# A layer of graph mixing and a mixture of experts: squares on TensorE, experts cut in the order of need and partly beside the first tiles, one half of each late pair by GpSimd

## The chip, the core and the metric

One core of a Trainium2 chip runs the whole program. The metric is the device time of one execution in microseconds. Below, PE is TensorE, DVE is VectorE, ACT is ScalarE, POOL is GpSimd and SP is SyncE.

## What is computed

8192 tokens of 256 values (x is 64 x 128 x 256) go through two residual stages. The second is a mixture of eight experts with the two best for each token.

```python
def reference(x, adj, gnn_w, gnn_b, Wg, bg, W1, W3, W2):
    a = adj * d[:, None] * d[None, :]             # d = rsqrt(adj.sum(1))
    x = x + einsum('nm,bmo->bno', a, layernorm(x) @ gnn_w) + gnn_b
    t = layernorm(x)
    logits = t @ Wg + bg
    top_vals, top_idx = top_k(logits, 2)
    gate_w = zeros.at[token, top_idx].add(softmax(top_vals))
    for e in range(8):                            # W1, W3: 256x512, W2: 512x256
        y += gate_w[:, e] * ((silu(t @ W1[e]) * (t @ W3[e])) @ W2[e])
    return x + y
```

## The kernel before

**Numbers in two halves.** The products of the experts run in 16-bit floats, each operand as a high and a low half: three products (high x high, high x low, low x high) give nearly the precision of 32 bits. The weights are scaled first by a power of two that is worked out from the largest sum of their squares. So every piece of weights (128 x 1024 values; an expert has three: w1, w3, w2) has to be *squared* (L683, on ACT, in bf16) and summed (`sum_squares`, L1273, on PE), and later *cut*: the high half by ACT (`cut_weights`, L697), the low half by DVE (`low_weights`, L963), or for one piece of each pair of experts (the w2 of the second) by POOL in two passes, a scaling (L520) and a subtraction (L526).

**Where the halves lie.** The tile `weights` has nine slots for eight experts. The raw weights of expert e lie in slot e + 1; its halves are written into slot e, where the raw weights of the expert before lay. So an expert's cut waits for the low halves of the one before, and the order is that of the numbers.

**Groups.** Phase 1 goes over 16 groups of 512 tokens, each of four rows of 128: statistics and normalising (DVE, ACT L602), `z` (PE L1203, two banks), its copy `zt` (ACT L641), `gnn` (PE L1218, L1220), the residual with statistics (DVE L843), the second normalising (ACT L659), the high parts of the rows (ACT L670) and the low parts (POOL L481). The rows are turned (PE L1233), taken from the bank half by ACT (L649) and half by DVE (L862), and multiplied with the router (PE L1251). `route` picks two experts (DVE), `picks_before` counts tokens ahead (PE), `places` gives each token its row in a region of the expert (DVE), and `scatter` writes the rows there: eight indirect DMAs of POOL (L509). There are two row buffers, so that the high parts of group n wait for the scatter of group n - 2.

**The lead.** Steps 0 to 5 (`lead_step` on each engine) have groups alone, because the first tiles need four groups of tokens and the weights. Squares stand in steps 1 to 4, the scales at the end of step 4, and the cut of all eight experts in steps 4 and 5 (`CUT_IN`). SP issues a pair's weights behind the x of group n + 2, in the order of steps. After step 5 DVE makes the early table (`early_table`: which expert and rows the first nine tiles take, from the counts of four groups) and routes group 4.

**Tiles.** A tile is 256 rows of one expert: SP loads it transposed (L387), PE makes the up products (L1337, 48), ACT the silu (L620) and high halves (L610), DVE the product (L1082) and low halves (L1068), PE the down products of the tile before (L1309, 24), DVE scales them (`scale_y`, L1105), and POOL adds them into the output (`add`, L545, two indirect DMAs). Steps 6 to 15 have a group and two tiles each, here called *a* and *b*: products of the group (z, gnn), tile a, down products, turned rows and router of the group before (`finish`), tile b, down products. In a step POOL has the low parts, the add of the last tile of the step before, a scatter, and the add of tile a. The last 51 tiles follow without groups. In step 8 a middle table is made for the next tiles. There are 71 tiles in all.

## Time and profile before

| | us |
|---|---|
| median of three runs (853.17 to 859.49) | 856.5 |
| the profiled execution | 856.92 |
| its span, first to last instruction | 855.0 |
| PE busy | 741.9 |
| DVE busy | 542.7 |
| ACT busy | 437.9 |
| POOL busy | 425.8 |
| first up product of a tile | 161.32 |

The span is what the trace covers; the 1.9 us beside it lie around the first and the last instruction. Busy times are shares of the whole; which engine is the bound has to be read stage by stage.

### The profile page before, as it was taken

The page shows a single profiled execution, that of the slowest core. Times are in us where ns is not written, and L with a number is a line of the kernel's source. Part 1 is how long each engine was busy: PE and PEld are TensorE (multiplying, and loading weights), DVE is VectorE, ACT ScalarE, POOL GpSimd, SP SyncE. Part 2 cuts the span into 40 slices and gives each one's busy share as a digit, 9 for nine tenths or more (in the row PEclk, how much of TensorE's full clock was granted, in tenths as well). Part 3 has the DMA queues.
Part 4 walks back from the last instruction along what each step waited for, and adds up shares of the span by engine and source line. Part 5 has one row for each costly group of instructions (what it writes and reads, how often), then busy time and mean ns, then how long its engine had stood idle before and what let it go on. Part 6 is the DMA issues. An engine that isn't in the chain of part 4 may idle for free. (4 is left out here: it accounts for less than half of the span.)

```text
span 855.0 us, 22863 instructions
## 1 busy us (share of the span) xinstructions
PE 741.9 (87%) x6457; PEld 631.4 (74%) x6462; DVE 542.7 (63%) x1911; ACT 437.9 (51%) x1027; POOL 425.8 (50%) x431
## 2 busy tenths in 40 slices
PE   5687352698989999999887999999999999999991
PEld 4455142586778888788776888888888888888881
DVE  4555586775777778877664566556656655665561
ACT  3768856374657666667632444344434434443430
POOL 2156556276668666667664444344334434433442
PEclk9799655898999999999989999999999999999997
DMA  7984302355555456545446554554455445445532
GB/s 237 316 288 138 100 9 92 88 156 85 114 138 140 111 117 127 126 115 126 94 97 142 76 72 55 72 75 64 60 75 74 55 71 75 62 63 75 74 44 31
DMA packets 149676, 88.28 MB, mean 103 GB/s; under 512 B 100209, under 2 KB 141298, under 8 KB 149618
## 3 DMA queue, kind: packets, MB, share of 16 engines
q1 hardware_dynamic: 122866, 51.08, 25.6%
q0 software_dynamic: 26752, 36.46, 23.7%
q8 instruction: 32, 0.52, 0.3%
q14 instruction: 26, 0.21, 0.1%
HBM read 21.89 MB, written 47.00 MB: 81 GB/s over the span
## 5 line engine op out<-in xcount | busy, mean ns | idle before, releaser
L1337 PE MATMUL bank<-xt,weights 128*128 128x256 f16 x3408 | 391.8, 275 | 4.4 <-DVE shared L1082 4.4
L1337 PEld LDWEIGHTS bank<-xt,weights 128*128 x3408 | 334.6, 99 | 47.9 <-issue 5.3
L545 POOL DMA_INDIRECT out_dram<-y,target x142 | 222.0, 1564 | 283.7 <-DVE y L1105 241.5
L620 ACT ACTIVATE silu<-bank,silu_scale 128x256 f32<-128x256 f32 x284 | 133.9, 472 | 196.6 <-PE bank L1337 175.5
L1309 PE MATMUL bank<-weights,shared 128*128 x1704 | 197.7, 273 | 0.9 <-DVE shared L1068 0.3
L1309 PEld LDWEIGHTS bank<-weights,shared 128*128 128x128 f16 x1704 | 165.8, 98 | 22.6 <-issue 3.2
L610 ACT CAST shared<-shared 128x256 f16<-128x256 f32 x284 | 113.4, 399 | 92.0 <-DVE shared L1082 91.7
L509 POOL DMA_INDIRECT routed<-rows,slot_index x128 | 127.2, 993 | 48.8 <-issue 48.8
L1082 DVE SCALAR_TENSOR_TENSOR shared<-bank,up_scale,silu 128x256 f32<-128x256 f32 x284 | 131.7, 481 | 24.6 <-ACT silu L620 21.5
L1068 DVE TENSOR_TENSOR shared<-shared 128x256 f16<-128x256 f32 x284 | 132.9, 468 | 15.8 <-ACT shared L610 2.5
L1062 DVE CAST target<-staged 128x2 uint32<-128x2 int32 x71 | 12.2, 172 | 147.2 <-DMA out_dram<-y,target 147.2
L1220 PE MATMUL bank<-gw_sb,zt 128*128 128x256 f32 x256 | 81.3, 445 | 0.0
L481 POOL TENSOR_TENSOR rows<-xn,rows 128x256 f16<-128x256 f32 x64 | 46.9, 948 | 67.0 <-ACT rows L670 67.0
L1105 DVE TENSOR_SCALAR y<-bank,gate 128x256 f32<-128x256 f32 x142 | 62.1, 479 | 8.7 <-PE bank L1309 8.7
L1220 PEld LDWEIGHTS bank<-gw_sb,zt 128*128 128x128 f32 x256 | 48.2, 209 | 13.4 <-issue 2.2
L843 DVE TENSOR_TENSOR h<-bank,xg 128x256 f32<-128x256 f32 x64 | 26.5, 418 | 41.4 <-PE bank L1220 41.4
L1218 PE MATMUL bank<-bias,ones 3*128 3x256 bf16 x64 | 18.7, 292 | 39.2 <-ACT zt L641 36.4
L1203 PE MATMUL bank<-adj_t,xn 128*128 128x128 f32 x256 | 43.0, 308 | 3.5 <-ACT xn L602 3.5
L1203 PEld LDWEIGHTS bank<-adj_t,xn 128*128 128x128 f32 x256 | 40.7, 220 | 6.1 <-issue 3.6
L1218 PEld LDWEIGHTS bank<-bias,ones 3*128 3x128 bf16 x64 | 5.9, 92 | 52.7 <-ACT zt L641 38.2
L641 ACT COPY zt<-bank 128x256 f32<-128x256 f32 x64 | 22.8, 366 | 38.7 <-PE bank L1203 38.1
L659 ACT ACTIVATE xn<-h,shift,inv_std 128x256 f32<-128x256 f32 x64 | 35.3, 592 | 5.5 <-DVE shift L833 5.5
(143 smaller groups left out, 574.0 us busy)
## 6 DMA issues: line engine op xcount, KB each, us to landing
weights<-in_L_ffn_W_dram SPq DMA_DIRECT2D x24, 512.0 KB, 7.7
xg<-in_x_dram SPq DMA_DIRECT2D x16, 512.0 KB, 5.1
out_dram<-h SPq DMA_DIRECT2D x16, 512.0 KB, 3.3
out_dram<-y,target POOLq DMA_INDIRECT x142
routed<-pad_rows SPq DMA_DIRECT2D x8, 264.0 KB
routed<-rows,slot_index POOLq DMA_INDIRECT x128
xt<-routed SPq DMA_TRANSPOSE x71, 3.8
xr<-routed SPq DMA_DIRECT2D x71, 8.0 KB
```

The costliest lines, as they stand in the source:

```text
L481: nc.gpsimd.tensor_tensor(rows16[:, par, t, D:2 * D], xn2[:, par, t, :], rows16[:, par, t, 0:D], ALU.subtract).then_inc(low_ready, 1)
L509: pool.indirect_dma_start(routed, bass.IndirectOffsetOnAxis(ap=slot_index[:, par, k, t:t + 1], axis=0), rows[:, par, t, :], None).then_inc ...
L545: pool.indirect_dma_start(out, bass.IndirectOffsetOnAxis(ap=target[:, par, c:c + 1], axis=0), y[:, par, c, :], None, compute_op=ALU.add).t ...
L610: nc.scalar.copy(hh[:, par, 0, hc, :], hid[:, hc, :]).then_inc(hid_high, 1)
L620: nc.scalar.activation(silu[:, hc % 2, :], bank[hc][:, 0:TILE], ACT.Silu, scale=silu_scale[:, 0:1]).then_inc(silu_ready, 1)
L1068: nc.vector.tensor_tensor(hh[:, par, 1, hc, :], hid[:, hc, :], hh[:, par, 0, hc, :], ALU.subtract).then_inc(hid_low, 1)
L1082: nc.vector.scalar_tensor_tensor(hid[:, hc, :], bank[hc][:, TILE:2 * TILE], up_scale[:, 0:1], silu[:, hc % 2, :], ALU.mult, ALU.mult).then ...
L1105: scaled = nc.vector.tensor_scalar(y[:, par, c, :], y_bank(i, par, c), gate[:, par, c:c + 1], None, ALU.mult)
L1203: mm = nc.tensor.matmul(bank[t % 2][:, c * P:(c + 1) * P], xn[:, par, t, c * P:(c + 1) * P], adj_t[:, :], start=True, stop=True)
L1220: mm = nc.tensor.matmul(o, zt[:, t % 2, c * P:(c + 1) * P], gw_sb[:, c, :], start=False, stop=(c == KC - 1))
L1309: mm = nc.tensor.matmul(y_bank(i, par, c), hh[:, par, a, hc, c * P:(c + 1) * P], halves[:, bass.ds(w + ((4 + b) * PIECE + hc * D), D)], st ...
L1337: mm = nc.tensor.matmul(bank[hc][:, side * TILE:(side + 1) * TILE], halves[:, bass.ds(w + ((2 * side + a) * PIECE + k * HID + hc * P), P)] ...
```

## The change

1. **Squares.** PE squares the weights itself: it multiplies blocks of 128 columns of their upper 16 bits (`tops`, a bf16 view with a stride of two) with themselves, 48 products for each pair, in steps 1 to 4. The diagonal of the sum is then cut out by DVE and summed by one product. ACT has no squares and PE no `sum_squares`.
2. **Loads.** x of groups 2 and 3 go to a buffer of their own and are issued at the start, between the first two pairs of weights; each later pair comes a step sooner.
3. **Order of the experts.** `cut_order` and `lying` (DVE, in the early table, now inside step 5) work out at run time in which order the first tiles need the experts, and where each comes to lie. There are ten slots. The cut reads its addresses with `value_load`, two for each piece.
4. **When they are cut.** In step 5 only the first pair, all six low halves by DVE. The others are cut in steps 6 to 9: pieces 0 and 1 behind tile b of the step before, pieces 2 to 5 ahead of tile a; the low half of piece 5 by POOL. PE waits, ahead of tile i, for the low halves of the i-th expert of the order.
5. **The lead.** PE and ACT take the first z products and copies of the next group inside the step before; `gnn` has four banks there; the early table comes ahead of the residuals of group 5.

```diff
@@ constants
-    SQUARES, CUTS = 4, 4
-    CUT_IN = {SQUARES: (0, 1), SQUARES + 1: (2, 3)}
-    DVE_PIECES = 5
+    PAIRS = E // PAIR
+    FREE = 2
+    LEAD_GNN = (2, 3, 5, 6)
+        def cut_behind(n):
+            return n - LEAD if n - LEAD < PAIRS else None
+        def cut_beside(n):
+            return n - (LEAD + 1) if 0 < n - (LEAD + 1) < PAIRS else None
+        def lows_by_dve(k, j):
+            return k * 3 + j + 1 - max(0, k // PAIR - 1)
@@ sync
+            load_ahead(2, 0)
+            load_weights(1)
+            load_ahead(3, 1)
@@ gpsimd
             def low_weights(q):
-                e = q * PAIR + 1
+                k = q * PAIR + 1
+                pool.wait_ge(order_ready, 1)
+                to = pool.value_load(cut_to[0:1, k:k + 1], ...)
+                source = pool.value_load(cut_from[0:1, k:k + 1], ...)
                 pool.wait_ge(w_high, (q + 1) * 3 * PAIR)
...
                         add(i - 1, 1 - tile_par)
+                    if cut_beside(n):
+                        low_weights(cut_beside(n))
                     scatter(n - 1, 1 - par)
@@ scalar, step with tiles
                         take_z(n, 3)
+                    if cut_beside(n):
+                        high_weights(cut_beside(n), (2, 3))
                     if not is_first(n, LEAD + 2):
                         normalise2(n - 1, 1 - par, range(2))
...
+                    if cut_beside(n):
+                        high_weights(cut_beside(n), (4, 5))
                     load_silu(n - (LEAD + 1))
...
+                    if cut_behind(n):
+                        high_weights(cut_behind(n), (0, 1))
@@ vector
+            def last_lead_step(n, par):
+                largest()
+                route(n - 2, par)
+                scales()
+                places(n - 2, par)
+                early_table()
+                residual(n, par, range(0, 2))
+                low_weights(0, (0, 1))
+                statistics1(n + 1, 1 - par)
+                residual(n, par, range(2, G))
+                take_rows(n - 1)
+                low_weights(0, (2, 3))
+                inverse(n + 1, 0, std1_ready, norm1_ready)
+                low_weights(0, (4, 5))
+                inverse(n, 1, std2_ready, norm2_ready)
...
                         inverse(n + 1, 0, std1_ready, norm1_ready)
+                    if cut_beside(n):
+                        low_weights(cut_beside(n), (2, 3, 4))
                     tile(*early(n, par, 0), before_y=lambda: take_rows(n - 1))
                     route(n - 1, 1 - par)
                     tile(*early(n, par, 1), midway=lambda: places(n - 1, 1 - par))
+                    if cut_behind(n):
+                        low_weights(cut_behind(n), (0, 1))
@@ tensor
+            def square_weights(q):
+                pe.wait_ge(w_loaded[q], 48 * PAIR)
...
+                for e in range(q * PAIR, (q + 1) * PAIR):
+                    for b in range(SLOT // P):
+                        at = (e + FREE) * SLOT + b * P
+                        mm = nc.tensor.matmul(bank[SUM][:, b % 4 * P:(b % 4 + 1) * P], tops[:, at:at + P],
+                                              tops[:, at:at + P], start=False, ...)
...
                 pe.wait_ge(xt_loaded[par], (i - par) * 8 + 16)
+                if is_first(i, EARLY):
+                    k = min(i, E - 1)
+                    pe.wait_ge(w_low, lows_by_dve(k, 1 if k % PAIR and k > PAIR else 2))
+                    if k % PAIR and k > PAIR:
+                        pe.wait_ge(w_low_pool, k // PAIR)
...
-                        pe.wait_ge(w_low, DVE_PIECES * (CUTS + 1))
-                        pe.wait_ge(w_low_pool, CUTS)
```

POOL's queue, in before, from the low parts of step 7 (L481) through the add of tile 1 (L545), the note and scatter of group 6 (L493 to L509) to the add of tile 2:

```order
L481 TENSOR_TENSOR rows<-xn,rows 128x256 x4
L545 DMA out_dram<-y,target 8448x256 x2
L493 TENSOR_TENSOR rows<-top 128x4
L494 COPY rows<-token 128x4
L495 CAST rows<-top_index 128x4
L499 TENSOR_SCALAR token<-token 128x4
L509 DMA routed<-rows,slot_index 67840x264 x8
L545 DMA out_dram<-y,target 8448x256 x2
```

The same place now (L525 low parts, L590 adds, L553 the scatter, L561 and L562 the loads of the addresses):

```order
L525 TENSOR_TENSOR rows<-xn,rows 128x256 x4
L590 DMA out_dram<-y,target 8448x256 x2
L561 TENSOR_LOAD cut_to
L561 ISA x2
L562 TENSOR_LOAD cut_from
L562 ISA x2
L567 ISA
L567 TENSOR_TENSOR weights<-weights,w_scale 128x1024
L572 ISA
L572 TENSOR_TENSOR weights<-weights 128x1024
L537 TENSOR_TENSOR rows<-top 128x4
```

The two passes of the late half stand between the add of tile 1 and the scatter of group 6.

ACT's queue at the end of the lead, in before, from the root of the scale at the end of step 4 (L741) to the copies of z in step 5 (L641); L697 are high halves:

```order
L741 ACTIVATE norm<-norm 128x1
L697 ACTIVATE weights<-weights,w_scale 128x1024 x4
L659 ACTIVATE xn<-h,shift,inv_std 128x256 x4
L697 ACTIVATE weights<-weights,w_scale 128x1024 x8
L641 COPY zt<-bank 128x256 x2
```

Now, from the same root (L747), which opens step 5, to the first high half of the cut (L732):

```order
L747 ACTIVATE norm<-norm 128x1
L715 CAST rows<-xn 128x256 x2
L686 COPY zt<-bank 128x256
L715 CAST rows<-xn 128x256 x2
L686 COPY zt<-bank 128x256
L694 COPY rows_t<-bank 128x1024
L730 TENSOR_LOAD cut_to
L730 ISA x2
L731 TENSOR_LOAD cut_from
L731 ISA x2
L732 ISA
L732 ACTIVATE weights<-weights,w_scale 128x1024
```

Twelve high halves stood between the root and the next copy of z; now the copies of group 5 come ahead of the first one.

DVE's queue now, ahead of tile a in step 7 (L858 and L859 are the last of the statistics, L1116 the first instruction of the tile); in before L1049 follows the statistics directly:

```order
L858 RECIPROCAL inv_std<-std 128x4
L859 SCALAR_TENSOR_TENSOR shift<-mean_var,inv_std 128x4
L989 TENSOR_LOAD cut_to
L989 ISA x2
L990 TENSOR_LOAD cut_from
L990 ISA x2
L992 ISA x2
L992 SCALAR_TENSOR_TENSOR weights<-weights,w_scale 128x1024
L989 TENSOR_LOAD cut_to
```

Three such pieces stand there, the third low half of the expert of tile a and two of the expert of tile b.

## Rows read from the trace of the kernel before

**Rows 1.** 100 to 155 us: busy PE, PEld, DVE, ACT, POOL; PEclk, DMA, GB/s.
```profile
100.00:155.00 55.00, 19.70 (x100) 15.06 (x100) 41.86 (x92) 31.29 (x46) 30.05 (x24) 0.58 0.12 39
```

**Rows 2.** The same view, steps 7, 8 and 9, from z to z.
```profile
178.87:210.08 31.21, 27.33 (x228) 22.51 (x227) 18.33 (x76) 17.43 (x40) 20.98 (x27) 0.89 0.54 119
210.08:236.28 26.20, 24.93 (x228) 20.81 (x227) 19.07 (x76) 17.30 (x40) 17.90 (x21) 1.00 0.61 130
236.28:263.40 27.12, 24.76 (x229) 20.98 (x226) 22.28 (x97) 17.23 (x40) 17.52 (x21) 1.00 0.52 117
```

**Rows 3.** Timeline, TensorE before the first tile (start, us, engine, line, what, idle before).
```profile
146.53 0.39 PE L1218 MATMUL bank<-bias,ones 3*128 3x256 bf16 x1 [9.33 <-ACT zt L641]
...
155.95 0.19 PE L1259 MATMUL bank<-picks,before 128*128 128x32 bf16 x1 [4.46 <-DVE picks L887]
...
161.32 1.06 PE L1337 MATMUL bank<-xt,weights 128*128 128x256 f16 x4
```

**Rows 4.** The tile `weights`, the cut's instructions (shortest/median/longest ns).
```profile
L697 ACT ACTIVATE weights<-weights,w_scale x24: 1131/1133/1150, 94.9 to 145.1; 128x1024 f16<-128x1024 f32 x24
L963 DVE SCALAR_TENSOR_TENSOR weights<-weights,w_scale x20: 1252/1280/3136, 96.0 to 145.5; 128x1024 f16<-128x1024 f32 x20
L520 POOL TENSOR_TENSOR weights<-weights,w_scale x4: 1894/2127/2170, 103.4 to 146.4; 128x1024 f32<-128x1024 f32 x4
L526 POOL TENSOR_TENSOR weights<-weights x4: 2123/2503/2881, 105.4 to 148.7; 128x1024 f16<-128x1024 f32 x4
```

**Rows 5.** Timeline of the lead, the scatters and what frees the row buffers.
```profile
39.90 1.41 DVE L824 BATCH_NORM_STATS2 stats<-xg 128x6 f32<-128x256 f32 x4 [3.27 <-DMA xg<-in_x_dram]
...
49.41 1.11 POOL L509 DMA_INDIRECT routed<-rows,slot_index  x1 [0.87 <-issue]
...
68.96 1.05 POOL L509 DMA_INDIRECT routed<-rows,slot_index  x1 [0.97 <-issue]
...
81.37 0.71 ACT L670 CAST rows<-xn 128x256 f16<-128x256 f32 x2 [4.01 <-DMA routed<-rows,slot_index]
...
86.39 1.05 POOL L509 DMA_INDIRECT routed<-rows,slot_index  x1 [0.57 <-issue]
```

**Rows 6.** Timeline, the early table on VectorE beside GpSimd, and SyncE behind it.
```profile
146.40 2.16 POOL L520 TENSOR_TENSOR weights<-weights,w_scale 128x1024 f32<-128x1024 f32 x1 [4.48 <-ACT weights L697]
...
147.07 1.52 DVE L1005 TENSOR_SCALAR count_i<-count 128x8 int32<-128x8 f32 x1
...
148.74 2.12 POOL L526 TENSOR_TENSOR weights<-weights 128x1024 f16<-128x1024 f32 x1 [0.18 <-POOL weights L520]
...
148.83 2.06 DVE L1008 CAST whole<-count_i 128x8 f32<-128x8 int32 x1
...
152.95 0.17 DVE L995 TENSOR_SCALAR tile_weights<-tile_expert 128x9 int32<-128x9 f32 x1
...
154.05 1.36 SPq L387 DMA_TRANSPOSE xt<-routed  x1
```

**Rows 7.** Timeline, step 7 (first row) and step 8: tile a, tile b, the add.
```profile
199.97 4.90 PE L1337 MATMUL bank<-xt,weights 128*128 128x256 f16 x24
...
217.06 5.40 PE L1337 MATMUL bank<-xt,weights 128*128 128x256 f16 x48
...
220.25 0.86 DVE L1082 SCALAR_TENSOR_TENSOR shared<-bank,up_scale,silu 128x256 f32<-128x256 f32 x2
...
226.73 0.69 DVE L862 COPY rows_t<-bank 128x1024 f16<-128x1024 f16 x1
...
227.34 0.87 DVE L1105 TENSOR_SCALAR y<-bank,gate 128x256 f32<-128x256 f32 x2
...
227.79 2.78 PE L1337 MATMUL bank<-xt,weights 128*128 128x256 f16 x24
...
229.03 1.57 POOL L545 DMA_INDIRECT out_dram<-y,target  x1 [4.36 <-DVE y L1105]
...
230.91 1.56 POOL L545 DMA_INDIRECT out_dram<-y,target  x1 [0.30 <-issue]
```

More of the change, by code:

```diff
@@ L218, in build @@
         bias_moved = sem("bias_moved")
-        x_loaded = [sem(f"x_loaded{i}") for i in range(2)]
-        w_loaded = [sem(f"w_loaded{i}") for i in range(SQUARES)]
+        x_loaded = [sem(f"x_loaded{i}") for i in range(4)]
+        w_loaded = [sem(f"w_loaded{i}") for i in range(PAIRS)]
         h1_stored = [sem(f"h1_stored{i}") for i in range(2)]
@@ L305, in phase1_steps @@
         def phase1_steps(step, between, recount):
-            for n in range(SQUARES):
-                step(n, n % 2, "squares")
-            step(SQUARES, SQUARES % 2, "scales")
-            for n in range(SQUARES + 1, LEAD + 1):
-                step(n, n % 2, "cut")
+            for n in range(LEAD + 1):
+                step(n, n % 2, "lead")
             between()
@@ L450, in _ @@
             nc.gpsimd.memset(rows[:, :, :, D:ROW], 0.0)
+            for k in range(FREE):
+                nc.gpsimd.memset(slots[:, k:k + 1], float(k * 2 * SLOT))
+            nc.gpsimd.memset(next_at[:, E - 1:E], 0.0)
             steps.link(nc.gpsimd.memset(pad_rows[:, :, :], 0.0))
@@ L571, in step @@
                     scatter(n - 2, par)
-                for q in CUT_IN.get(n, ()):
-                    low_weights(q)
             def stored(groups):
@@ L727, in lead_step @@
                 take_z(n, 3)
-                square("scales", (0, 1), (0, 2), (1, 0), (1, 1), (1, 2))
-                square("squares", (0, 0))
-                if kind == "cut":
-                    cut(0, 4, 5)
-                normalise1(n + 1, 1 - par)
+                if not last:
+                    normalise1(n + 1, 1 - par)
                 if not is_first(n):
                     take_rows(n - 1, 0)
+                if last:
+                    high_weights(0, (0, 1, 2))
+                    root(n + 1, 0, stats1_ready, std1_ready)
+                    high_weights(0, (3, 4, 5))
+                    normalise1(n + 1, 1 - par)
+                else:
+                    take_z(n + 1, 0)
+                    take_z(n + 1, 1)
                 root(n, 1, stats2_ready, std2_ready)
@@ L1400, in step, with lead_step @@
                 else:
[L1401 to L1413 removed]
+                    lead_step(n, par)
+            def lead_step(n, par):
+                if n == LEAD:
+                    sum_diagonal()
+                gnn(n, 0)
+                z(n, par, 2)
+                gnn(n, 1)
+                z(n, par, 3)
+                gnn(n, 2)
+                if not is_first(n):
+                    turn_rows(n - 1, 1 - par, 0)
+                if not is_first(n, 2):
+                    picks_before(n - 2, par)
+                if n == LEAD:
+                    pe.wait_ge(sum_taken, 1)
+                    counts(ROUTED, SUM)
+                gnn(n, 3)
+                if 1 <= n <= PAIRS:
+                    square_weights(n - 1)
+                if not is_first(n):
+                    turn_rows(n - 1, 1 - par, 1)
+                    router(n - 1, 0)
+                if n < LEAD:
+                    z(n + 1, 1 - par, 0)
+                if not is_first(n):
+                    router(n - 1, 1)
+                if n < LEAD:
+                    z(n + 1, 1 - par, 1)
+            z(0, 0, 0)
+            z(0, 0, 1)
+            phase1_steps(step, lambda: None, lambda: counts(COUNTED, TURN))
             tiles_after(pe, tile, {MID - 1: lambda: pe.wait_ge(tiles_ready, 3)})
```

279 lines of the change are left out of this document (151 added, 128 removed).

## The prediction

> **What bounds the kernel now.** I read the busy time by stage first. From 100 to 155 us TensorE works 19.7 of 55 us, at a granted clock of 0.58 [rows 1]: this stage is bound by the cut of the weights. In the steps with two tiles each (called 7, 8, 9 here; the steps before 6 are the lead) TensorE works 24.9 of 26.2 us [rows 2]: there it is the bound, and whatever keeps it from starting a tile is paid in full. Step 7 is 5 us longer already, from a stall of its own. The timeline at the end of the lead shows TensorE idle 9.3 us until ScalarE, busy with the cut, copies zt, then 4.5 us until VectorE has routed group 4; the first tile starts at 161.32 [rows 3]. Each instruction of the cut: ScalarE 1.13 us, VectorE 1.28, GpSimd 2.13 and 2.50 for its two passes [rows 4]. Before has 24, 20 and 4 pairs of these, all ahead of the first tile.
>
> **The change, part by part.**
>
> *The lead gets shorter.* The squares leave ScalarE for TensorE; loads go out earlier; in the lead only the first pair of experts is cut. What sets the pace then is the circle of the row buffers: a scatter of eight DMAs, its landing, the high parts of the group two later, the low parts, the next scatter. Its period is 17.4 us at 69 to 86 us, and 19.6 one earlier [rows 5]. The change leaves this circle alone. Only its beginning moves: before, VectorE waited until 39.90 for the third x, whose load stood behind weights. I put the first scatter at 45 us against 49.41. Three periods of 17.4 later the fourth begins at 97.5 and has landed 12.4 us after (68.96 to 81.37 in rows 5), at 110.
>
> The counts of that group come to VectorE some 1 us before its scatter, at 96.5. The table took from 147.07 to 153.12 plus 0.8 us for its last four operations, but 3.2 us of that was GpSimd: two small operations took 1.52 and 2.06 us and ended as GpSimd's passes ended (148.56, 150.86) [rows 6]. Without that it is some 4 us. The 18 added operations (order, places of the weights) cost 0.24 us each as their neighbours do (eleven within 2.2 us, rows 6): 4.3 us. So the table ends at 105, and no pass of GpSimd is near it. The Trainium skill (SBUF — State Buffer, "Who interferes with whom") says that casts and tensor-scalar operations of VectorE in their faster modes and GpSimd instructions take one port pair in turn, each for a whole instruction. The trace agrees; were the 3.2 us something else, the first tile would come 3 us later.
>
> Behind the table VectorE has residuals and statistics of two groups (taken as 5 us, a quarter of its 19.1 in a whole step [rows 2]), six low halves (6 x 1.28 = 7.7) and a wait of 1 us for ScalarE. Each piece now reads two register values from memory, on the engine that works on it. The trace has no such load on ScalarE or VectorE. It costs nothing if the sequencer runs ahead of a piece of over 1 us; it can't cost more than SyncE's way from the table's last write (153.12) to its first transposing load (154.05), 0.9 us for each load [rows 6], 1.8 a piece. I take 0.3 a piece, near the low end because the pieces are long: 1.8. Then ScalarE normalises (four instructions of a quarter of a piece's elements each, taken as 2.1 us, two pieces), copies zt, and TensorE runs the products of group 6: 14.8 us before, less the 4.5 us of waiting for the routes, which are ready now, so 10.3 [rows 3]. 105 + 5 + 7.7 + 1 + 1.8 + 2.1 + 10.3 = 133, less some 2 for transposes and copies that overlap: first tile at 131. **Term 1: -30 us.** Bounds: periods of 19.6 and loads uncovered put it at 145 (-16); no load cost and an earlier first scatter at 125 (-36).
>
> The squares on TensorE: 48 products of 128 columns for each pair of experts; the nearest row has 256 columns and 0.116 us each (2.78 / 24, rows 7), so at most 5.6 us if the strided operand costs nothing of its own; they fall in the 12 us while scatters go out and land, and cost nothing. At half clock they would be 11 and the period might grow by up to 2 us: inside the bounds.
>
> *The steps with late halves get longer.* Steps 7, 8, 9 each cut a pair of experts now: 6 ScalarE pieces, 5 VectorE pieces, one GpSimd half of two passes. I take step 8 and count from its z (210.08) [rows 2, 7].
> - Tile a started at 6.98 (217.06). Now TensorE waits ahead of it for the third low half. VectorE was free for it at 10.17 (220.25). The two halves behind the tile before (3.2 us with loads) delay it by 1.6, since it waited for products there. Then one half: 1.6. So tile a starts at 13.4.
> - The two other low halves put VectorE at 16.6 instead of 10.2 for its first product; some slack is taken up, and its copy of the turned rows, which ended at 17.34 (227.42), ends at 23.0: +5.7.
> - Tile b started 0.4 after that copy. Now it waits for the half that GpSimd makes, and GpSimd's queue has it behind the add of the tile before, which waits for y. In the trace y ends 0.8 after the copy, the add starts 0.8 later and its two DMAs take 3.4 (229.03 to 232.47). Then a load, 0.3, and the passes, 2.13 + 0.18 + 2.50 = 4.8. Tile b starts 10.2 after the copy instead of 0.4: +9.8.
> - After such idling TensorE starts at half speed: in step 7 of before, after its stall, half a tile took 4.90 us against 2.78 [rows 7], with 0.89 granted over the step [rows 2]. +2.1.
>
> Sum: 5.7 + 9.8 + 2.1 = 17.6 a step, 52.8 for three. Step 9 also has the middle table, with the two halves behind tile b, ahead of its residuals: +2. Of this before already pays 5.0 in step 7 (31.21 against 26.20, the same half clock and a wait for the low parts) and 0.9 in step 9. **Term 2: +49 us.** Bounds: the 8.2 us of add and passes is firm for three tiles; with no clock loss and the copy only 3.3 later the term is 3 x 13.1 + 2 - 6 = 35; with half clock in tile a too (+3 a step) and loads uncovered (+4 a step) it is 70. GpSimd's scatter comes behind the passes, but it needs the places that are worked out inside tile b, so it isn't late for that. From step 10 on nothing differs, TensorE is the bound, and the difference stays.
>
> Sum: the profiled execution took 856.92 us, 0.4 above the median of the three runs, 856.5. 856.9 - 30 + 49 = **876 us**.
>
> **The rivals.**
> 1. *The late halves are covered: faster.* ScalarE is idle for 9 and VectorE for 7 us of a step [rows 2]. If both cut in their gaps, so that tile a is no later, and the add finds y early enough that tile b waits only for the two passes (4.8, + 2.1 of clock), a step costs 7 us: 21 - 6 = 15, and the time is 856.9 - 30 + 15 = 842. It decides below 11.3 us a step (3 x 11.3 + 2 - 6 = 30). Against it: the order puts the pieces between a product's needs, and the add stands ahead of the passes.
> 2. *The two terms cancel.* A lead of -34 with 36 lost, at the ends where loads and clock cost nothing: 859.
> 3. *Register loads cost what SyncE's row allows.* Lead: six pieces of each engine, +7; each step +6: 876 + 7 + 18 = 901. The Trainium skill (DMA: Bandwidth & Descriptors, "Latency and other measured facts") gives a floor of about 0.6 us for such a load; by that figure, an estimate from that page, two of them would be 1.2 us a piece and the time about 892. No row here shows how much of it is covered; the SyncE row holds one load and more, and is its ceiling.
> 4. *The lead isn't shortened,* because the DMA queue rather than the row buffers sets it: -12 in place of -30, 894. Against it: in the 55 us after 100 the queues moved 39 GB/s, so there is room ahead of the first tile [rows 1].
>
> **How the numbers follow.** The forecast has 0.55 (own range 865 to 888), rival 1 0.13, rival 2 0.17, rivals 3 and 4 together 0.15. What a measurement of this kernel can tell from no change is about 1%, 8.6 us. Faster by more: rival 1, 0.13. Within: rival 2, 0.17. Slower by more: the rest, 0.70. The range goes from 855 to 897: it holds the forecast's, most of rival 2 and half of 3 and 4, and leaves out rival 1.
>
> **What would show it right or wrong.** The first up product at 131 us (rivals 3, 4: after 138). Between 60 and 110 us scatters every 17 to 18 us. In steps 7, 8, 9: 43 to 45 us from z to z, with TensorE idle 4 us ahead of tile a for a VectorE half, and some 9 us ahead of tile b for GpSimd's second pass, which follows two adds. Steps from 10 on no longer than step 8 of before. If tile b starts within 3 us of the router's products, term 2 is wrong; if ScalarE's pieces follow at over 1.5 us, the loads aren't covered; if the clock stays at 1.0 over the waits, 6 us of term 2 go.

## The result, and the profile after

| | before | after |
|---|---|---|
| median, us | 857.81 (853.17 to 859.49, 4 runs) | 894.58 (891.69 to 895.92, 4 runs) |
| profiled span, us | 855.0 | 891.8 |
| granted clock, whole span | 0.937 | 0.924 |
| first up product of a tile | 161.32 | 135.13 |

The ratio is 1.044, with a 95% interval of 1.041 to 1.048: slower by 37 us, where the prediction had 19 us. The time lies inside the wide range (855 to 897) and outside the forecast's own (865 to 888). The sign and the two opposed terms came out as forecast; the size of the second did not, and the cause of most of that is a cost that the forecast had put too low, the register loads.

The lead first. VectorE has the table done some 48 us earlier than before (its `tile_weights` at 104.89 against 152.95 [rows 6]), and with none of the long small operations that stood there; then come residuals and the first low halves. This is the timeline of the kernel after; the first column is the start, the second the duration, and the bracket the idle time before it and what ended it:

```profile
44.61 1.11 POOL L553 DMA_INDIRECT routed<-rows,slot_index  x1 [2.17 <-issue]
...
64.58 1.05 POOL L553 DMA_INDIRECT routed<-rows,slot_index  x1 [2.29 <-issue]
...
82.18 1.05 POOL L553 DMA_INDIRECT routed<-rows,slot_index  x1 [2.29 <-issue]
...
98.27 0.17 DVE L1038 TENSOR_SCALAR count_i<-count 128x8 int32<-128x8 f32 x1
...
98.82 1.05 POOL L553 DMA_INDIRECT routed<-rows,slot_index  x1 [1.35 <-issue]
...
105.68 0.17 DVE L1054 TENSOR_TENSOR first<-first,expert_tmp 128x8 f32<-128x8 f32 x1
...
108.42 1.28 DVE L992 SCALAR_TENSOR_TENSOR weights<-weights,w_scale  x1 [1.45 <-issue]
110.05 1.28 DVE L992 SCALAR_TENSOR_TENSOR weights<-weights,w_scale  x1 [0.34 <-issue]
...
117.41 1.28 DVE L992 SCALAR_TENSOR_TENSOR weights<-weights,w_scale  x1 [1.50 <-ACT weights L732]
118.91 1.28 DVE L992 SCALAR_TENSOR_TENSOR weights<-weights,w_scale  x1 [0.22 <-ACT weights L732]
...
121.82 1.28 DVE L992 SCALAR_TENSOR_TENSOR weights<-weights,w_scale  x1 [1.34 <-issue]
...
127.32 0.39 PE L1302 MATMUL bank<-bias,ones 3*128 3x256 bf16 x1 [4.08 <-ACT zt L686]
...
135.13 5.40 PE L1436 MATMUL bank<-xt,weights 128*128 128x256 f16 x48
```

Scatters begin at 44.6, 64.6, 82.2 and 98.8. The first operation on the counts that took 1.52 us beside GpSimd [rows 6] takes 0.17 here. The point to look at is the bracket ahead of the *first* low half of each group of two: 1.3 to 1.5 us, where the second has 0.2 to 0.3.

The late steps 7, 8, 9 and then 10, from z to z, in the view by windows (length, then busy PE, PEld, DVE, ACT, POOL, then PEclk, DMA, GB/s). They answer to [rows 2]:

```profile
153.87:199.37 45.50, 27.57 (x227) 22.33 (x226) 24.58 (x81) 24.03 (x47) 25.37 (x28) 0.81 0.33 79
199.37:246.57 47.20, 29.31 (x228) 23.23 (x227) 24.79 (x81) 23.90 (x47) 22.00 (x23) 0.78 0.32 70
246.57:298.04 51.47, 30.20 (x228) 23.76 (x226) 29.51 (x104) 24.04 (x46) 21.92 (x23) 0.80 0.27 62
298.04:323.44 25.40, 24.68 (x229) 21.02 (x228) 19.42 (x76) 17.32 (x40) 17.62 (x21) 1.00 0.56 132
```

144.17 us for three steps against 84.53, +59.6; step 10 shows the tile steps whole again. Step 8 in the timeline, from z at 199.37 (it answers to [rows 7]):

```profile
210.38 0.16 DVE L859 SCALAR_TENSOR_TENSOR shift<-mean_var,inv_std 128x4 f32<-128x4 f32 x1
213.18 1.28 DVE L992 SCALAR_TENSOR_TENSOR weights<-weights,w_scale  x1 [2.63 <-ACT weights L732]
214.66 8.04 PE L1436 MATMUL bank<-xt,weights 128*128 128x256 f16 x48 [6.75 <-issue]
214.72 1.28 DVE L992 SCALAR_TENSOR_TENSOR weights<-weights,w_scale  x1 [0.26 <-issue]
216.22 1.28 DVE L992 SCALAR_TENSOR_TENSOR weights<-weights,w_scale  x1 [0.22 <-issue]
...
226.26 0.69 DVE L888 COPY rows_t<-bank 128x1024 f16<-128x1024 f16 x1 [0.97 <-PE bank L1316]
226.86 0.87 DVE L1172 TENSOR_SCALAR y<-bank,gate 128x256 f32<-128x256 f32 x2
228.56 1.56 POOL L590 DMA_INDIRECT out_dram<-y,target  x1 [4.39 <-DVE y L1172]
230.42 1.55 POOL L590 DMA_INDIRECT out_dram<-y,target  x1 [0.30 <-issue]
231.43 2.47 POOL L567 TENSOR_TENSOR weights<-weights,w_scale 128x1024 f32 x1
234.19 2.12 POOL L572 TENSOR_TENSOR weights<-weights  x1 [0.30 <-POOL weights L567]
236.66 4.68 PE L1436 MATMUL bank<-xt,weights 128*128 128x256 f16 x24 [9.03 <-POOL weights L572]
```

TensorE idles twice: 6.75 us ahead of tile a, and 9.03 us ahead of tile b, whose releaser is GpSimd's second pass, just behind y, the two DMAs of one add and the first pass. Tile a takes 8.04 us where it took 5.40 [rows 7]. And VectorE, done with the statistics at 210.54, starts the third low half only at 213.18. The releaser named there is ScalarE's high half, but ScalarE's pieces 2 and 3 ended at 208.96. The time lies in VectorE's own sequencer, as the view of line 989, the first of the two register loads, shows (shortest/median/longest ns), with the group of the low halves from the page (busy, mean ns | idle before it):

```profile
L989 DVEq TENSOR_LOAD <-cut_to x21: 299/310/1178, 106.4 to 267.0; - x21
L989 DVEq FUSED_REGOPS  x21: 183/190/206, 107.2 to 267.3; - x21
```
```profile
L992 DVE SCALAR_TENSOR_TENSOR weights<-weights,w_scale x21 | 27.0, 1284 | 16.4 <-issue 9.7
```

16.4 us of idle time over 21 low halves is 0.78 us each. In step 8 the first load starts at 210.4, while the last instruction of the statistics still runs, and takes the longest time, 1.18 us; the second takes 0.69.

### The profile page after: what moved, and what is told of

The parts are those of the page before. It is cut to its first block and busy times, and to the rows that moved or that the text cites. A ratio compares the mean times of both kernels' runs of the same rounds, so it can differ in the third digit from the quotient of the medians.

```text
span 891.8 us, 23513 instructions
## 1 busy us (share of the span) xinstructions
PE 743.8 (83%) x6607; PEld 639.6 (72%) x6608; DVE 540.4 (61%) x1935; ACT 418.7 (47%) x1003; POOL 421.5 (47%) x432
## 3 DMA queue, kind: packets, MB, share of 16 engines
HBM read 21.89 MB, written 47.00 MB: 77 GB/s over the span
## 5 line engine op out<-in xcount | busy, mean ns | idle before, releaser
L1436 PE MATMUL bank<-xt,weights 128*128 128x256 f16 x3408 | 401.8, 279 | 51.2 <-POOL weights L572 27.1
L1436 PEld LDWEIGHTS bank<-xt,weights 128*128 x3408 | 339.4, 100 | 100.3 <-issue 52.9
L590 POOL DMA_INDIRECT out_dram<-y,target x142 | 223.0, 1571 | 286.4 <-DVE y L1172 243.9
L553 POOL DMA_INDIRECT routed<-rows,slot_index x128 | 127.5, 996 | 71.3 <-issue 71.3
L1135 DVE TENSOR_TENSOR shared<-shared 128x256 f16<-128x256 f32 x284 | 129.4, 456 | 15.3 <-ACT shared L655 2.5
L525 POOL TENSOR_TENSOR rows<-xn,rows 128x256 f16<-128x256 f32 x64 | 46.1, 894 | 98.7 <-ACT rows L715 98.7
L1304 PE MATMUL bank<-gw_sb,zt 128*128 128x256 f32 x256 | 79.5, 437 | 0.0
L1304 PEld LDWEIGHTS bank<-gw_sb,zt 128*128 128x128 f32 x256 | 47.5, 207 | 13.1 <-issue 2.0
L1284 PE MATMUL bank<-adj_t,xn 128*128 128x128 f32 x256 | 40.6, 292 | 8.2 <-ACT xn L647 8.2
L1284 PEld LDWEIGHTS bank<-adj_t,xn 128*128 128x128 f32 x256 | 37.8, 204 | 10.4 <-ACT xn L647 4.8
L869 DVE TENSOR_TENSOR h<-bank,xg 128x256 f32<-128x256 f32 x56 | 22.9, 415 | 28.7 <-PE bank L1304 28.6
L992 DVE SCALAR_TENSOR_TENSOR weights<-weights,w_scale x21 | 27.0, 1284 | 16.4 <-issue 9.7
```

The source lines that it names most:

```text
L525: nc.gpsimd.tensor_tensor(rows16[:, par, t, D:2 * D], xn2[:, par, t, :], rows16[:, par, t, 0:D], ALU.subtract).then_inc(low_ready, 1)
L553: pool.indirect_dma_start(routed, bass.IndirectOffsetOnAxis(ap=slot_index[:, par, k, t:t + 1], axis=0), rows[:, par, t, :], None).then_inc ...
L590: pool.indirect_dma_start(out, bass.IndirectOffsetOnAxis(ap=target[:, par, c:c + 1], axis=0), y[:, par, c, :], None, compute_op=ALU.add).t ...
L1135: nc.vector.tensor_tensor(hh[:, par, 1, hc, :], hid[:, hc, :], hh[:, par, 0, hc, :], ALU.subtract).then_inc(hid_low, 1)
L1284: mm = nc.tensor.matmul(bank[t % 2][:, c * P:(c + 1) * P], xn[:, par, t, c * P:(c + 1) * P], adj_t[:, :], start=True, stop=True)
L1304: mm = nc.tensor.matmul(o, zt[:, t % 2, c * P:(c + 1) * P], gw_sb[:, c, :], start=False, stop=(c == KC - 1))
```

## The experiments

Ratios are to the kernel before, timed on the same chip, with 95% intervals. "A step" is from z to z. Where nothing else is said, a difference in time is one between medians; one that is read from a traced execution is named so. The code is cut to the lines that matter, and `...` stands for what is left out.

One thing to know ahead of them: the first scatters come at slightly different times in each execution. In the kernels whose lead is unchanged (after, experiments 1, 2, 5 and 7) the fourth scatter begins at 98.82, 97.94, 96.98, 97.20 and 97.31, and the first tile at 135.13, 134.20, 133.52, 133.31 and 133.29. From the one to the other it is 36.0 to 36.5 us in all five. So what a change does to the lead is counted below from the fourth scatter.

**1. VectorE makes all six low halves of a late pair; GpSimd none** (the register loads and the order stay).

```diff
-                        low_weights(cut_beside(n), (2, 3, 4))      # vector
+                        low_weights(cut_beside(n), (2, 3, 4, 5))
-                    if cut_beside(n):                              # gpsimd
-                        low_weights(cut_beside(n))
... (and the counts of low halves that are waited for)
```

> VectorE makes all six low halves of each late pair, GpSimd none. Theory A (tile b waits for GpSimd because its two passes stand behind the add of the tile before, which waits for y: 9.1 us of idling and 1.9 us of half clock in each of three steps): tile b starts within 1 us of the router's products again; VectorE has one piece more ahead of tile a's first product, 1.5 us a step. 894.6 - 3 x 11 + 3 x 1.5 = 866 us. Rival R (the cost of a late half is the work, whoever does it, since VectorE is now full): VectorE's sixth piece delays tile a's products and the copy of the rows by nearly what GpSimd's wait did: 885 to 895. Rival L (register loads are most of the excess): 890.

862.24 us, ratio 1.005 (1.002 to 1.007): 32 us less than the change as made. The windows of steps 7, 8, 9:

```profile
152.95:190.62 37.67, 27.83 (x228) 22.39 (x226) 26.69 (x82) 24.05 (x47) 21.30 (x26) 0.86 0.40 96
190.62:226.31 35.69, 26.51 (x229) 21.60 (x227) 26.79 (x82) 24.07 (x47) 18.57 (x21) 0.90 0.40 94
226.31:268.71 42.40, 29.80 (x228) 23.18 (x226) 31.77 (x105) 23.79 (x46) 18.40 (x21) 0.80 0.33 76
```

115.76 instead of 144.17, 28.4 us less by the trace. Tile b begins 12.2 us after tile a in step 8 instead of 22.0. So GpSimd's half, worth 1.5 us on VectorE, cost some ten a step (9.5 by the trace, 10.8 by the medians). That is the larger part of the loss, and it is in the place the prediction had given it.

**2. GpSimd's two passes ahead of the group's low parts and both adds.**

```diff
+                    if cut_beside(n):
+                        low_weights(cut_beside(n))
                     (low parts, add of the tile before, ...)
-                    if cut_beside(n):
-                        low_weights(cut_beside(n))
                     scatter(n - 1, 1 - par)
```

> GpSimd's two passes stand ahead of its low parts in steps 7, 8, 9, with the same work. They can run as soon as ScalarE's sixth high half is there, 13 us after z, where GpSimd is idle for some 7 us. Theory A: the passes end about when the low parts of the next group can start anyway, tile b waits for nothing, 894.6 - 3 x 11 = 861 us. Rival R (the two passes cost wherever they stand, by late low parts or by holding up VectorE beside them): the low parts come 3 to 5 us later and the turned rows with them: 872 or more.

866.75 us, ratio 1.011 (1.006 to 1.017): between the theory's 861 and its rival's 872. 28 of the 32 us are back, with GpSimd still doing the work, so it was the place in the queue that cost them. By the trace steps 7 to 9 take 118.57 us, 25.6 less; the rest of the 28 is from an earlier lead and step 6, which this edit doesn't touch. What is missing shows above all in step 7 (40.53 us against 37.67 in experiment 1), as a new collision; low halves of VectorE and GpSimd's passes:

```profile
165.99 1.29 DVE L992 SCALAR_TENSOR_TENSOR weights<-weights,w_scale  x1 [0.98 <-issue]
167.49 4.25 DVE L992 SCALAR_TENSOR_TENSOR weights<-weights,w_scale  x1 [0.22 <-issue]
```
```profile
168.17 2.49 POOL L567 TENSOR_TENSOR weights<-weights,w_scale 128x1024 f32 x1
170.96 2.77 POOL L572 TENSOR_TENSOR weights<-weights  x1 [0.31 <-POOL weights L567]
```

An instruction of 1.28 us took 4.25 and ended (171.74) inside the second pass. The first pass took 2.49 us, about what it takes with VectorE idle in the kernel after (2.47). By the Trainium skill (SBUF — State Buffer, "Who interferes with whom"), a VectorE instruction with two inputs in SBUF, as this one has, contends with a GpSimd instruction that reads SBUF, and whoever issues first has the shared ports for its whole instruction. The trace agrees that the two collide. It doesn't bear out the order: the low half began 0.68 us before the first pass and was still the one held 2.97 us.

**3. The addresses as numbers in place of the register loads**, on VectorE, ScalarE and GpSimd. It holds only for inputs where the order is that of the numbers, as here.

```diff
-                    to = dve.value_load(cut_to[0:1, k:k + 1], ...)
-                    source = dve.value_load(cut_from[0:1, k:k + 1], ...)
+                    to, source = k * 2 * SLOT, (k + FREE) * SLOT
```

> The cut's addresses are written as numbers (with these inputs every expert has a tile, so the order is that of their numbers) in place of two register loads a piece on ScalarE, VectorE and GpSimd; the table that works them out stays. In the trace VectorE is idle 5.1 us ahead of its six pieces in the lead and 4.0 us ahead of its five in step 8. Theory L (these gaps are the loads, and they are what tile a waits for beyond the forecast): the lead gets 4 to 5 us shorter, each late step 3 to 4: 894.6 - 5 - 11 = 879 us. By the forecast's 0.3 us a piece: -1.8 and 3 x -1: 890.

877.43 us, ratio 1.023 (1.017 to 1.028): 17 us less. The forecast's 0.3 a piece gave 890, the size read from the trace after gave 879. By the traces the first tile comes at 129.78 instead of 135.13, 30.7 us after the fourth scatter (99.08) instead of 36.3: 5.6 us. Steps 7 to 9 take 133.75 instead of 144.17: 10.4. VectorE, and TensorE at tile a, in step 8:

```profile
200.27 0.16 DVE L857 SCALAR_TENSOR_TENSOR shift<-mean_var,inv_std 128x4 f32<-128x4 f32 x1
200.35 3.67 DVE L989 SCALAR_TENSOR_TENSOR weights<-weights,w_scale 128x1024 f16<-128x1024 f32 x3
...
201.83 6.69 PE L1433 MATMUL bank<-xt,weights 128*128 128x256 f16 x48 [3.73 <-issue]
```

No gap at all: three pieces in 3.67 us behind the statistics. The 2.63 us above were not a wait for ScalarE. The trace has no idle time of VectorE ahead of any of the 21 low halves now, where the kernel after had 16.4 us. Tile a starts 11.4 us after z instead of 15.3, and TensorE idles 3.73 us ahead of it instead of 6.75, close to the 4 us that the prediction gave as its sign. The half clock is not what was saved: tiles a and b together still lose 11.4 us to it in the three steps, as against 11.0 in the kernel after. The loads of all three engines went at once here; how much of the 17 us is ScalarE's isn't separated.

**4. The loads made twice**, VectorE's in the cut alone.

```diff
+                    for _ in range(2):
                         to = dve.value_load(cut_to[0:1, k:k + 1], ...)
                         source = dve.value_load(cut_from[0:1, k:k + 1], ...)
```

> The changed kernel with each of VectorE's register loads in the cut made twice (42 more loads). In the trace a piece in a row of pieces starts 1.50 us after the one before though it takes 1.22, and a first piece comes 1.3 to 1.5 us after the engine is free: 0.7 us a load. Theory L: pieces in a row come every 2.9 us, first ones after 2.8: lead +9 us, each late step +4.5 to 7: 917 to 925 us. If the sequencer covers loads and the gaps were waits for ScalarE, below 900.

912.46 us, ratio 1.068 (1.060 to 1.076): +18, less than the theory's 917 and well above the 900 below which the sequencer would have covered the loads. The first tile is at 140.25, 43.3 us after the fourth scatter (96.98) instead of 36.3: +7.0. Steps 7, 8 and 9 grew by 5.5, 4.3 and 5.6 us.

```profile
107.83 1.28 DVE L994 SCALAR_TENSOR_TENSOR weights<-weights,w_scale  x1 [2.69 <-issue]
...
176.24 1.28 DVE L994 SCALAR_TENSOR_TENSOR weights<-weights,w_scale  x1 [4.19 <-issue]
178.96 1.28 DVE L994 SCALAR_TENSOR_TENSOR weights<-weights,w_scale  x1 [1.44 <-issue]
```

From piece to piece 2.72 us instead of 1.50: two more loads are 1.22 us, 0.61 each. Then two loads leave 0.28 of the 1.50 (0.28 + 2 x 0.61), and the pace of a row of pieces is set by the sequencer. The engine's 1.28 us lie beside it, which is why a following piece shows only 0.22 us of gap. The Trainium skill (DMA: Bandwidth & Descriptors, "Latency and other measured facts") gives a floor of about 0.6 us for such a load; these runs agree, on VectorE's queue.

**5. The lead alone.** Pairs 1 to 3 are not cut, and every tile takes the weights of the first two experts of the order: this leaves out three quarters of the cut.

```diff
         def cut_behind(n):
-            return n - LEAD if n - LEAD < PAIRS else None
+            return None
         def cut_beside(n):
-            return n - (LEAD + 1) if 0 < n - (LEAD + 1) < PAIRS else None
+            return None
... (tile_weights limited to the first two slots, and TensorE's waits to the first pair)
```

> Leaves work out: the pairs 1 to 3 are not cut at all, and all tiles use the weights of the first two experts of the order; the rest is as in the changed kernel. It takes term 2 away and leaves term 1. By the step lengths of the trace (steps 7 to 9: 144.5 us against 84.5 before) theory A expects 894.6 - 60 = 835 us, and steps of 25.4 to 27 us. If the late halves also make the rest slower, or part of the 60 us is from elsewhere (GpSimd's queue behind two scatters in step 7, which before paid 5 us too), it is above 838: step 7 then keeps its stall of 5 us, 840.

831.38 us, ratio 0.970 (0.965 to 0.975): the shorter lead is worth 26 us, and all of the late cut 63. The expectation missed: it had 835, and 840 if step 7 kept its stall, and step 7 keeps it here, 30.1 us against 31.21 in before. Steps 7 to 9 take 84.60 us, as in before (84.53), so the 59.6 us by which they grew are all of the late cut; the other 3.8 us between the two traces are from ahead of step 7 and behind step 9. Step 9 is 3.8 us longer than step 8 (29.14 and 25.36) with no late half in it, which in before was 0.9: that is the middle table.

**6. Both repairs together**, 1 and 3.

> VectorE makes all six low halves, and the addresses are numbers (no register loads in the cut). If the wait for GpSimd and the loads are two separate costs, their savings add: the first took the changed kernel from 894.6 to 862.2, the second to 877.4, so 862.2 - 17.2 = 845 us, faster than before (858). If the loads only cost because GpSimd's passes stand behind them too, or VectorE's six pieces fill the room that the loads left, 852 to 858.

844.96 us, ratio 0.987 (0.981 to 0.993). 894.6 - 32.3 - 17.2 = 845.1: the two costs add up. It is faster than before, but with the restriction of 3.

**7. Products of constants in TensorE's waits** ahead of tiles 2 to 7, on the kernel after.

```diff
                 pe.wait_ge(xt_loaded[par], (i - par) * 8 + 16)
+                if is_first(i, E) and i >= PAIR:
+                    for _ in range(48 if i % 2 == 0 else 72):
+                        nc.tensor.matmul(bank[TURN][:, D:2 * D], ones[:, :], pad_rows[:, 0, 0:P].bitcast(BF16), ...)
```

> The changed kernel with products of constants into an unused half bank in TensorE's waits: 48 of 256 columns (5.4 us at full clock) ahead of tiles 2, 4, 6, and 72 (8.1 us) ahead of tiles 3, 5, 7; the waits were 6.5 and 9 us. Theory C (the waits cost a half clock behind them besides their length: 2.6 us in tile a, 1.9 in tile b in step 8): the granted clock of steps 7 to 9 goes from 0.8 to over 0.9 and the time to 894.6 - 13 = 881 us. Rival (the clock's fall has another cause, or the work of the tiles isn't on the path while VectorE and ScalarE are late): 890 to 896.

882.37 us, ratio 1.028 (1.024 to 1.033): 12 us less. By the traces 8.9 us of it lie in steps 7 to 9 (135.24 against 144.17); the first tile is 1.8 us earlier as well, and of that 1.5 by the fourth scatter, which the products don't touch. The granted clock in the three steps is 1.00, 1.00 and 0.93, where it was 0.81, 0.78 and 0.80. TensorE in step 7:

```profile
160.69 5.40 PE L1420 MATMUL bank<-pad_rows,ones 128*128 128x256 bf16 x48
167.22 5.41 PE L1440 MATMUL bank<-xt,weights 128*128 128x256 f16 x48 [1.13 <-DVE weights L992]
```

**8. A general kernel with the repairs:** VectorE makes six low halves, and each expert's two addresses are loaded once, those of a late pair ahead of time.

```diff
+            def addresses(k):                                      # on ScalarE and VectorE
+                if k not in at_k:
+                    at_k[k] = (dve.value_load(cut_to[0:1, k:k + 1], ...),
+                               dve.value_load(cut_from[0:1, k:k + 1], ...))
+                return at_k[k]
...
+                    def rows_and_addresses():
+                        if cut_behind(n):
+                            addresses(cut_behind(n) * PAIR), addresses(cut_behind(n) * PAIR + 1)
+                        take_rows(n - 1)
-                    tile(*early(n, par, 0), before_y=lambda: take_rows(n - 1))
+                    tile(*early(n, par, 0), before_y=rows_and_addresses)
```

> VectorE makes all six low halves; each engine reads the two addresses of an expert once in place of three times, and those of a late pair ahead: ScalarE ahead of tile b, VectorE ahead of its copy of the turned rows. Theory L (a load takes about 0.7 us of its engine's own time unless a piece of 1.28 us runs beside it; 24 loads fewer and the rest where the engine waits anyway): lead 2 to 3 us shorter, each late step 2 to 3: 851 to 854 us. Rival (four loads ahead of the copy are 2.9 us on the path to tile b, which eats the gain): 859 to 864.

855.9 us, ratio 0.999 (0.996 to 1.002): between the theory and its rival. The kernel to compare with is that of experiment 6, which has no loads at all and takes 844.96. The first tile comes at 129.89, 32.5 us after the fourth scatter (97.36), against 36.3 in the kernel after and 31.7 (experiment 6) or 30.7 (experiment 3) with constants: the loads of the first pair, four on each of the two engines, cost 0.9 to 1.8 us instead of 4.6 to 5.6. But the loads of the next pair stand ahead of VectorE's copy of the turned rows, which now comes late, already in step 6. That step takes 21.89 us against 17.10 with constants, because tile b starts 2.4 us later behind tile a and runs at half clock, 5.23 us for 24 products instead of 2.78. Step 8 takes 34.40 against 31.19; steps 7 and 9 differ by 0.6 and 0.4. Tile b of step 6, and step 8:

```profile
141.35 5.23 PE L1450 MATMUL bank<-xt,weights 128*128 128x256 f16 x24
...
198.06 6.83 PE L1450 MATMUL bank<-xt,weights 128*128 128x256 f16 x48 [3.93 <-issue]
...
207.35 1.06 PE L1332 MATMUL bank<-ident,rows 128*128 128x128 f16 x16
...
210.09 0.69 DVE L892 COPY rows_t<-bank 128x1024 f16<-128x1024 f16 x1 [2.48 <-PE bank L1350]
```

The rows were turned by 208.41 and VectorE was free at 207.60 (the 2.48 back from 210.09); the gap is four loads of 0.62. So the copy is 1.7 us late, and the router's second products and tile b with it. These loads were moved, not hidden; steps 6 and 8 hold 8.0 of the 10.0 us between the two traced executions.

**9. One more piece behind tile b** on kernel 8: pieces 0, 1, 2 behind, 3 to 5 beside.

```diff
-                        high_weights(cut_beside(n), (2, 3))
+                        high_weights(cut_beside(n), (3,))
-                        low_weights(cut_beside(n), (2, 3, 4, 5))
+                        low_weights(cut_beside(n), (3, 4, 5))
```
(and `(0, 1)` behind tile b becomes `(0, 1, 2)` on both engines)

> The kernel with six low halves by VectorE and register loads ahead of time (855.9 us), with one more piece of each late pair moved behind tile b: pieces 0, 1, 2 behind, 3 ahead of tile a on ScalarE, low halves 3, 4, 5 ahead of it on VectorE. Theory: in that kernel TensorE still idles 3.9 us ahead of tile a of step 8, for the first of VectorE's four low halves, which starts 196.58 behind the statistics. With piece 2 behind tile b tile a waits for nothing of the cut; the group's products lose up to 1.1 us because ScalarE's piece 2 comes ahead of a copy of z. Gain 1 to 3 us in each of three steps: 847 to 853, point 850. Rival: what the piece costs behind tile b is what it gave ahead of tile a, since VectorE and ScalarE are as full in both places: 855 to 858.

858.01 us, ratio 1.001 (0.999 to 1.003). The wait ahead of tile a is gone and tile a takes 5.40 us at the full clock; the rival holds all the same. Tile b starts 16.1 us after tile a in step 8 where kernel 8 has 13.1:

```profile
197.20 5.40 PE L1450 MATMUL bank<-xt,weights 128*128 128x256 f16 x48
...
204.81 0.40 ACT L653 CAST shared<-shared 128x256 f16<-128x256 f32 x1 [2.48 <-DVE shared L1160]
...
208.68 1.03 PE L1332 MATMUL bank<-ident,rows 128*128 128x128 f16 x8 [2.83 <-POOL rows L525]
...
212.22 0.69 DVE L892 COPY rows_t<-bank 128x1024 f16<-128x1024 f16 x1 [2.48 <-issue]
...
213.31 5.28 PE L1450 MATMUL bank<-xt,weights 128*128 128x256 f16 x24
```

The wait has moved from one tile to the next. The trace shows three links of it. ScalarE waits 2.48 us for a product of VectorE, which VectorE makes only behind its three low halves (they end at 203.49). The low parts and the turned rows follow ScalarE, and TensorE waits 2.83 us for them. Then the four loads hold VectorE's copy back by 2.48 us. That VectorE, with six low halves in a step, sets the step in all these kernels is argued from this; no experiment here takes its work away to show it.

**10 and 11. Products of constants ahead of the late tiles a:** 16 on kernel 9, 32 on kernel 8 (the edit of 7, for even tiles).

> The same, with 16 products of constants (256 columns, 1.8 us at the full clock) ahead of each late tile a, in the time that TensorE would idle. If the wait ahead of tile a is still over 2 us and what halves the clock of tile a, tile a takes 5.4 instead of 6.8 us: 1.4 us a step less than the one beside it, some 4 us in all. If the wait is gone, the products only delay: up to 1.8 us a step, 5 us more than the one beside it.

> The kernel with six low halves by VectorE and register loads ahead of time (855.9 us, tile a at half clock, 6.83 to 7.08 us after a wait of 3.9), with 32 products of constants (3.5 us at the full clock) in that wait, pieces where they are. Theory of the half clock: tile a at 5.4, three times 1.4 to 1.6 us less: 851 to 852. Rival (the next element of the chain, VectorE's low halves and copies, sets the step, not tile a's length): 855 to 857.

The first gave 857.98 us, ratio 1.002 (1.000 to 1.004), the same as kernel 9: no wait was left to fill, and the 1.6 to 1.8 us by which tile a came later, counted from z, were taken up behind it. The second gave 854.23 us, ratio 0.997 (0.995 to 0.999), and tile a takes 5.42 us. Its step 8:

```profile
198.23 5.42 PE L1454 MATMUL bank<-xt,weights 128*128 128x256 f16 x48 [0.37 <-DVE weights L1003]
212.02 4.01 PE L1454 MATMUL bank<-xt,weights 128*128 128x256 f16 x24
```

Tile b doesn't start earlier for it: 13.8 us after tile a, against 13.1 in kernel 8. The median lies between the theory (851 to 852) and the rival (855 to 857), and its interval overlaps that of kernel 8, so whether the products help there is not settled. On the kernel after, where tile b waits for a chain that hangs on tile a's end, they gave 8.9 us by the trace. This has the lowest median of the kernels here that keep the order general, 0.3% below before.

## Where the prediction was right, and where it was wrong

Right: the sign; the two opposed terms; a lead paced by the row buffers; tile b waiting for GpSimd behind y and two DMAs; step 10 whole again at 25.40 us. By the steps:

- **Scatters** at 44.6 (forecast 45), with periods of 20.0, 17.6 and 16.6 (17.4), the fourth at 98.8 (97.5). The table ended at 105.9 (105). The small operations took 0.17 us with no GpSimd pass near, which bears out that the 3.2 us were the passes.
- **The squares on TensorE** left no mark: the scatters kept the period of before within 0.4 us. No run takes them out by themselves. The lead was 26 us shorter by the first tile (26.2) and by experiment 5 (26), not 30. It holds 4.6 to 5.6 us of register loads (experiments 6 and 3), where the forecast had 1.8.
- **Tile b against the copy.** Step 8: 9.7 us from the copy's end (226.95) to tile b (236.66), forecast 10.2. GpSimd's half as a whole: forecast 9.8 + 2.1 less one piece of 1.6, 10.3 a step, 31 in three; experiment 1 gave 32 by the medians and 28.4 by the trace of steps 7 to 9. Right.
- **Tile a after z.** 15.3 us in step 8, forecast 13.4, and the copy ended at 27.6, forecast 23.0. Without loads it is 11.4 (experiment 3): they cost 3.9 us there, and the forecast had two pieces at 0.3, partly hidden, on this path.
- **The clock.** The forecast took 2.1 us a step, for tile b alone. Tile b gave 1.3, 1.9 and 1.6 us (4.09, 4.68, 4.40 against 2.79 in experiment 7); tile a, left to the bounds, gave 1.5, 2.6 and 2.1. Sum 11.0 against 6.3, and experiment 7 got 8.9 back in these steps.
- **The middle table** made step 9 longer than step 8 by 4.3 us; forecast 2. Experiment 5 has 3.8 of it with no late halves.
- **The sign for the loads** was put on the wrong engine: "if ScalarE's pieces follow at over 1.5 us, the loads aren't covered". Two of them took 2.35 us in step 8, 1.18 a piece, so by this sign they were covered. VectorE's were not.
- **Rival 3** has +7 for the lead and +6 a step. Its own price, 1.5 us a piece above the forecast's, gives 9 for six pieces and 7.5 for VectorE's five; the prediction doesn't say why it took less.

**The step that failed** is the term for the register loads: "I take 0.3 a piece, near the low end because the pieces are long". It is right for a piece that follows another (0.22 to 0.48). But ahead of a row the sequencer does not run far ahead: the first load starts only while the last instruction before the row is running (106.4 in the lead, 210.4 in step 8). So the first piece of a row shows 1.3 to 1.5 us in the lead and 2.63 beside tile a of step 8, and rows here are two or three pieces long. The mean was 0.78 on VectorE. With the loads gone the time fell by 17.2 us; the forecast held 1.8 for the lead and 1.5 a step, 6.3 in all. That is 11 of the 18 us by which it missed, and the mechanism of rival 3 at less than half of its extra price (11 of 25 us). The second step that was mis-sized is the clock, 11.0 us against 6.3: the forecast left tile a at full speed, though the stall that it set ahead of tile a (4 us) is of the kind that it priced at tile b. The Trainium skill (DMA: Bandwidth & Descriptors, "Latency and other measured facts") has a floor of about 0.6 us a load, by which the prediction had worked out 892. These runs agree with the floor (0.61), but that 892 lies so near to 894.6 is partly luck: it holds some 22 us for loads (6.3 and the 16 between 876 and 892), of which 17.2 were there, and nothing for tile a's clock.

The miss adds up from the trace of one execution (spans: +36.8 against a forecast of +19): lead 3.8, step 6 1.2, steps 7 to 9 10.6, after step 9 2.2, together 17.8. In steps 7 to 9 the parts are 6.2 for tile a's clock, 1.5 the other way for tile b's, and 5.9 for loads over their 4.5: 10.6 as well. This last split puts the rest of the loads' cost down by experiment 3 and assumes that the middle table's excess and the timing ahead of tile a cancel otherwise; it is a working, not a measurement.

Open: what makes a first load take up to 1.18 us where the median is 0.31; what the 2.2 us behind step 9 are (that stretch takes 591.6 us in before and 591.8 in experiment 5, which has no late cut, 593.1 to 595.1 in the kernels with one, but 591.3 in that of experiment 4); and whether VectorE alone sets the late steps of kernels 8 to 11.

## What to carry to other kernels

A register load that stands right ahead of an instruction is not hidden by the length of that instruction, only by the one before it in the same unbroken row: load an address once, not once for each piece that uses it, and count each *first* piece in full. Work handed to an idle engine must be judged by what stands ahead of it in that engine's queue: 4.6 us of GpSimd cost ten a step because it followed an add that itself waited for the end of the chain, and ahead of that add it cost 1.5 us a step more than the same half on VectorE. And a wait of some microseconds on TensorE is paid a second time in the products behind it, 11 us in six tiles here. Last, count a change from an event that it can't have moved: executions of one and the same lead differed by 1.8 us at the first tile.

## What the hardware showed that was not expected

- From one piece to the next in a row it was 1.50 us with two register loads on VectorE, 2.72 with four, 1.22 with none: 0.61 a load. The load proper is 0.30 to 0.31 us (median), the arithmetic behind it 0.19; the first one of a row took up to 1.18.
- TensorE ran tile a at 6.7 to 7.7 us instead of 5.4 behind waits of 3.3 to 3.9 us (experiments 3, 6 and 8), and at 6.8 to 8.3 behind waits of 5.4 to 7.8 (the kernel after, experiments 1 and 2); with products of constants in the wait 5.41. The longer wait wasn't always the dearer one: 8.04 behind 6.75, 6.92 behind 6.45, but 8.19 behind 5.40 in experiment 1. The clock granted over steps 7 to 9 was 0.78 to 0.81, and 1.00 in step 10.
- A 1.28 us low half of VectorE took 4.25 us beside two passes of GpSimd, 3.0 more: whoever moves GpSimd's work earlier has to look at what VectorE does then.
